# A vision-transformer layer on one core: weights folded in PSUM, the first steps written out for each engine, and another order at the end of the image stage

## The chip, the cores and the metric

The kernel runs on one core of a Trainium2 chip. The metric is the device time of one execution in microseconds, the median of several; less is better.

## The reference

64 images of 196 tokens and 192 channels pass through a patch embedding, an attention block of 12 heads and a feed-forward block in which one of three experts is chosen for each image.

```python
t = (t - mu) * rsqrt(var + EPS) * gamma + beta          # patches of x_cat, five shifted copies summed
h = einsum('bnp,dp->bnd', t, W) + b
q, k, v = layernorm(h) @ qkv_weight.T                    # 12 heads of 16
attn = softmax(layernorm(q) * SCALE @ layernorm(k).T)
h = h + (attn @ v) @ proj_weight.T
y = layernorm(h)
scores = softmax(mean(y, axis=1) @ Wg.T); sel = top_1(scores)
h = h + scores[sel] * (gelu(y @ W1[sel] + b1[sel]) @ W2[sel] + b2[sel])
```

## The kernel before

There are two stages. In the image stage each engine's program handles several images at once at different depths: GpSimd adds the shifted copies, TensorE multiplies, ScalarE squares, exponentiates and makes the high float16 half of each split operand, and VectorE makes the low half, the norms and the transposes. Engines wait for each other through counting semaphores only, so the written order in each engine's list sets the order of the work. Before this stage the qkv weights are centred ("folded") and split into high and low halves by VectorE. A common `step` serves the first ten steps (calls for images that don't exist fall away), the loop, and two steps more; then each engine has a written list for the last images, in which image 63 is `(last, 0)`, 62 is `(last, -1)` and so on, and into which the splitting of the three experts' weights is woven. After it h1 and y2 have gone to DRAM, the gate picks the experts, and the second stage runs the feed-forward block image by image.

Of the kernel before, what the change touches and what calls it, by code (L numbers as in the profile page):

```python
# [82 lines left out]
def build_vit(nc, own, opposite, tokW, tokGamma, tokBeta, tokB, qkvW, projW, gateW, W1, b1, W2, b2, out):  # L83
# [12 lines left out]
    with ExitStack() as ctx:  # L96
        def sem(name):
            return ctx.enter_context(nc.semaphore(name))
# [126 lines left out]

        qkv_gs = Z[:, 0:4 * HEADS].rearrange("p (k g) -> p k g", k=2)
# [12 lines left out]
        weights_high = sem("weights_high")  # L239
        const_ready = sem("const_ready")  # L240
# [119 lines left out]
        def _(sp):  # L360
# [81 lines left out]

            over_images(sp, step)
# [16 lines left out]
            save_h1(last, -1)  # L460
            save_h1(last, 0)
            save_y2(last, 0)
# [51 lines left out]
        def _(pool):  # L514
# [111 lines left out]

            over_images(pool, step)
# [4 lines left out]
            add_cols(last, -2)  # L632
            shift_normed_tokens(last, -4)
            root_normed_tokens(last, -4)
            sum_squares(last, -3)
            root_h1(last, -7)
            add_own(last, -2)
            add_rows(last, -1)
            root_tokens(last, -3)
            add_cols(last, -1)  # L640
            shift_normed_tokens(last, -3)
            root_normed_tokens(last, -3)
            sum_squares(last, -2)
            add_own(last, -1)
            root_h1(last, -6)
            sum_squares(last, -1)
            root_tokens(last, -2)
            add_rows(last, 0)
            shift_normed_tokens(last, -2)
            root_normed_tokens(last, -2)  # L650
            add_cols(last, 0)
            add_own(last, 0)
            root_h1(last, -5)
            root_tokens(last, -1)
            sum_squares(last, 0)
            shift_normed_tokens(last, -1)
            root_normed_tokens(last, -1)
            expert_stack(0)
# [4 lines left out]
            root_h1(last, -3)  # L663
            root_h1(last, -2)
            expert_stack(1)
            root_h1(last, -1)
# [5 lines left out]
        def _(act):  # L672
            def expert_high(e):
                act.wait_ge(experts_in, 16 * (2 * e + 4))
                act.activation(w1_all[:, e, 0], w1_raw.rearrange("p k f -> p (k f)"), ACT.Copy, scale=S_W)
                act.activation(w2_all[:, e, 0], w2_raw.rearrange("p c d -> p (c d)"), ACT.Copy,  # L676
                               scale=S_W).then_inc(high_taken, 1)

# [138 lines left out]

            over_images(act, step)
# [14 lines left out]
            values(last, -4)  # L833
            exps(last, -5, 6)
            exps(last, -5, 7)
            norm_h1(last, -7)
# [3 lines left out]
            high_y2(last, -7)  # L840
            exps(last, -5, 8)
            exps(last, -5, 9)
            keys(last, -4, 0)
            square_x(last, -2)
            exps(last, -5, 10)
            exps(last, -5, 11)
            high_y(last, -3)
            exps(last, -4, 0)
            exps(last, -4, 1)
            keys(last, -4, 1)  # L850
            exps(last, -4, 2)
            square_qk(last, -3, 0)
            exps(last, -4, 3)
            square_qk(last, -3, 1)
            values(last, -3)
            exps(last, -4, 4)
            exps(last, -4, 5)
            exps(last, -4, 6)
            exps(last, -4, 7)
            square_x(last, -1)  # L860
            high_qk(last, -3, 0)
            high_qk(last, -3, 1)
            norm_h1(last, -6)
            exps(last, -4, 8)
            high_a(last, -5)
# [4 lines left out]
            high_y2(last, -6)  # L870
            high_y(last, -2)
            keys(last, -3, 1)
            exps(last, -3, 0)
            exps(last, -3, 1)
            square_qk(last, -2, 0)
            square_qk(last, -2, 1)
            exps(last, -3, 2)
            exps(last, -3, 3)
            values(last, -2)
            exps(last, -3, 4)  # L880
            exps(last, -3, 5)
            expert_high(0)
            exps(last, -3, 6)
            exps(last, -3, 7)
            high_qk(last, -2, 0)
            high_qk(last, -2, 1)
            high_a(last, -4)
            square_x(last, 0)
            norm_h1(last, -5)
            keys(last, -2, 0)  # L890
            exps(last, -3, 8)
            high_y2(last, -5)
            high_y(last, -1)
            keys(last, -2, 1)
            exps(last, -3, 9)
            square_qk(last, -1, 0)
            exps(last, -3, 10)
            exps(last, -3, 11)
            exps(last, -2, 0)
            square_qk(last, -1, 1)  # L900
            exps(last, -2, 1)
            exps(last, -2, 2)
            exps(last, -2, 3)
            exps(last, -2, 4)
            values(last, -1)
            exps(last, -2, 5)
            exps(last, -2, 6)
            high_a(last, -3)
            norm_h1(last, -4)
# [3 lines left out]
            high_y2(last, -4)  # L913
            keys(last, -1, 0)
            exps(last, -2, 8)
            exps(last, -2, 9)
            keys(last, -1, 1)
            exps(last, -2, 10)
            high_y(last, 0)
            exps(last, -2, 11)  # L920
            exps(last, -1, 0)
            exps(last, -1, 1)
            square_qk(last, 0, 0)
            square_qk(last, 0, 1)
            exps(last, -1, 2)
            exps(last, -1, 3)
            expert_high(1)
            exps(last, -1, 4)
            exps(last, -1, 5)
            high_a(last, -2)  # L930
            exps(last, -1, 6)
            exps(last, -1, 7)
            high_qk(last, 0, 0)
            exps(last, -1, 8)
            high_qk(last, 0, 1)
            exps(last, -1, 9)
            norm_h1(last, -3)
            keys(last, 0, 0)
            high_y2(last, -3)
            exps(last, -1, 10)  # L940
            exps(last, -1, 11)
            values(last, 0)
            exps(last, 0, 0)
            exps(last, 0, 1)
            exps(last, 0, 2)
            exps(last, 0, 3)
            keys(last, 0, 1)
            exps(last, 0, 4)
            exps(last, 0, 5)
            exps(last, 0, 6)  # L950
            exps(last, 0, 7)
            high_a(last, -1)
# [6 lines left out]
            expert_high(2)  # L959
            high_a(last, 0)  # L960
            norm_h1(last, -1)
            high_y2(last, -1)
            norm_h1(last, 0)
# [28 lines left out]
        def _(dve):  # L992
# [58 lines left out]
            def prepare_weights():  # L1051

                dve.wait_ge(setup_mm, 2)
                for k in range(2):
                    for sums, cols in ((W, slice(0, 2 * D)), (S[0], slice(2 * D, 3 * D))):
                        self_step(dve.scalar_tensor_tensor(qkv_raw[:, k, cols], sums[:, 0:cols.stop - cols.start], -1.0 / D,
                                                           qkv_raw[:, k, cols], ALU.mult, ALU.add))
# [3 lines left out]
                for k in range(2):  # L1061
                    self_step(dve.scalar_tensor_tensor(
                        qkv_raw[:, k, 0:2 * D].rearrange("p (g e) -> p g e", e=HD),
                        qkv_gs[:, k].unsqueeze(2).to_broadcast([128, 2 * HEADS, HD]), -1.0 / HD,
                        qkv_raw[:, k, 0:2 * D].rearrange("p (g e) -> p g e", e=HD), ALU.mult, ALU.add))
# [55 lines left out]
            def stats_tokens(im, d):  # L1121
                norm_stats(h0[im.slot(d, 4)], h0_ready, bn1, mv1, ln1_stat, im, d)
                if im.stands_at(1 - d):
                    prepare_projection()
                if im.stands_at(2 - d):
                    set_rows()
# [164 lines left out]
            prepare_weights()  # L1291
            dve.wait_ge(patch_weights_ready, 1)
            dve.wait_ge(blanks_ready, BLANKS)
            over_images(dve, step)

            last = Image(dve, B - 1, (B - 1) % 4)
            token_stats(last, -3)
            low_qk(last, -4, 0)
            low_qk(last, -4, 1)
            turn_a(last, -6)  # L1300
            low_y2(last, -7)
            turn_o(last, -5, 1)
            queries(last, -4, 0)
            turn_o(last, -5, 0)
            tokens(last, -3)
            residual(last, -6)
            stats_tokens(last, -3)
            queries(last, -4, 1)
            low_y(last, -3)
            stats_h1(last, -6)  # L1310
            sum_qk(last, -3, 0)
            sum_qk(last, -3, 1)
            root_qk(last, -3, 0)
            root_qk(last, -3, 1)
            turn_o(last, -5, 2)
# [3 lines left out]
            root_qk(last, -3, 5)  # L1319
            root_qk(last, -3, 6)  # L1320
            norm_attn(last, -5)
            root_qk(last, -3, 7)
            root_qk(last, -3, 8)
            root_qk(last, -3, 9)
            root_qk(last, -3, 10)
            norm_qk(last, -3, 0)
            norm_qk(last, -3, 1)
            low_qk(last, -3, 0)
            low_qk(last, -3, 1)
            token_stats(last, -2)  # L1330
            low_a(last, -5)
            queries(last, -3, 0)
            tokens(last, -2)
            turn_o(last, -4, 1)
            turn_o(last, -4, 0)
            queries(last, -3, 1)
            low_y2(last, -6)
            low_y(last, -2)
            turn_a(last, -5)
            turn_o(last, -4, 2)  # L1340
            stats_tokens(last, -2)
# [635 lines left out]
```

## Time and profile before

| | |
|---|---|
| median of 3 runs | 1410.03 us (1409.83 to 1412.27) |
| the profiled execution: time, its span | 1413.09 us, 1411.3 us |
| busy over the span | PE 94%, VectorE 83%, ScalarE 73%, GpSimd 60% |
| 20 to 40 us: PE busy | 9.37 of 20 us, granted clock 0.93, then 0.56 |
| 40 to 60 us: PE busy | 16.35 of 20 us, granted clock 0.96, then 0.70 |
| 600 to 700 us: PE, VectorE busy | 97.14, 87.28 of 100 us |
| 1000 to 1020 us: PE, VectorE, ScalarE busy | 15.66, 16.34, 15.63 of 20 us, granted clock 0.62 |
| 1020 to 1040 us: PE, VectorE, ScalarE busy | 10.09, 9.91, 8.37 of 20 us, granted clock 0.50 |
| ScalarE reading 384 columns from PSUM, mean | 0.49 us |

The profile's times count from the start of the span. PE is TensorE; the granted clock is a share of its full 2.4 GHz. The second stage begins with PE's matrices at 1050.24 us. In the stretch from 0 to 7.5 us all engines wait for the first loads.

### The profile page before, as it was taken

Reading aid. Unit: us, or ns where it says so; the run is one execution under the profiler, and the core shown is the slowest. Engines: PE = TensorE matmul, PEld = TensorE weight load, DVE = VectorE, ACT = ScalarE, POOL = GpSimd, SP = SyncE. Lnnn points to the kernel's source line nnn. Section 1 sums busy time; section 2 is a strip of 40 time slices with the busy share of each in tenths; the row PEclk is TensorE's granted clock in tenths of the full one; section 3 lists DMA queues with packets and bytes.
Section 4 is the critical chain, followed back from the end, with each engine's and each line's share of the span. In section 5 each row is a group of like instructions: output and inputs, shape, how many; then the busy total and the mean of one; then the engine's idle time right before and its main releaser. Section 6 shows DMA issues by size and latency. Waiting matters only on the chain. (4 is left out here: it accounts for less than half of the span.)

```text
span 1411.3 us, 44447 instructions
## 1 busy us (share of the span) xinstructions
PE 1329.8 (94%) x14888; PEld 1114.7 (79%) x14888; DVE 1165.6 (83%) x3393; ACT 1034.6 (73%) x2377; POOL 848.5 (60%) x914
## 2 busy tenths in 40 slices
PE   4899999999999999999999999999849999999998
PEld 3677777777777777777777777777549999999998
DVE  6688888888888888888888888889857777777776
ACT  1578888888888888888888888888735555555554
POOL 6788888888888888888888888896100000000000
PEclk8899999999999999999999999999759999999999
DMA  5243323323323323323322422431222323333232
GB/s 191 75 133 109 129 93 107 126 93 103 130 93 99 134 93 97 136 93 98 135 93 98 135 93 95 138 106 54 64 59 75 89 81 90 86 84 90 83 87 76
DMA packets 76575, 142.66 MB, mean 101 GB/s; under 512 B 10887, under 2 KB 59241, under 8 KB 76491
## 3 DMA queue, kind: packets, MB, share of 16 engines
q1 hardware_dynamic: 76524, 142.02, 31.9%
q8 instruction: 28, 0.46, 0.1%
q14 instruction: 23, 0.19, 0.0%
HBM read 109.86 MB, written 32.11 MB: 101 GB/s over the span
## 5 line engine op out<-in xcount | busy, mean ns | idle before, releaser
L1571 PE MATMUL bank<-arena 128*128 128x196 f16 (+3 forms) x3200 | 381.6, 267 | 7.6 <-DVE arena L1131 4.4
L749 ACT ACTIVATE arena<-bank 98x392 f32<-98x392 f32 x768 | 343.0, 503 | 46.9 <-PE bank L1678 46.2
L1571 PEld LDWEIGHTS bank<-arena 128*128 128x128 f16 (+2 forms) x3200 | 298.6, 109 | 40.2 <-issue 5.6
L1599 PE MATMUL bank<-arena 128*98 128x193 f32 x1536 | 280.6, 332 | 2.8 <-ACT arena L730 1.5
L1599 PEld LDWEIGHTS bank<-arena 128*98 128x98 f32 x1536 | 241.9, 164 | 21.2 <-issue 11.1
L1905 PE MATMUL bank<-arena 128*98 128x192 f16 x2304 | 221.0, 246 | 0.0
L1905 PEld LDWEIGHTS bank<-arena 128*98 128x98 f16 x2304 | 198.8, 124 | 0.0
L548 POOL TENSOR_TENSOR arena<-arena 128x1260 f32<-128x1260 f32 x64 | 182.9, 2858 | 6.6 <-DMA arena<-in_own 6.6
L980 ACT ACTIVATE arena<-arena 128x392 f16<-128x392 f32 x192 | 101.8, 530 | 103.9 <-PE bank L1905 103.8
L567 POOL TENSOR_TENSOR arena<-arena 128x1176 f32<-128x1176 f32 x64 | 172.3, 2692 | 0.5
L1700 PE MATMUL bank<-arena 98*32 98x196 f32 x3072 | 158.7, 339 | 2.6 <-issue 2.5
L1678 PE MATMUL bank<-arena 64*98 64x196 f16 x1536 | 144.0, 266 | 12.1 <-ACT arena L749 5.9
L1678 PEld LDWEIGHTS bank<-arena 64*98 64x98 f16 x1536 | 64.7, 120 | 109.4 <-issue 76.7
L1519 DVE SCALAR_TENSOR_TENSOR arena<-arena 128x392 f16<-128x392 f32 x192 | 102.8, 561 | 48.5 <-ACT arena L980 48.5
L559 POOL TENSOR_TENSOR arena<-arena 128x1176 f32<-128x1176 f32 x64 | 138.2, 2159 | 0.2
L975 ACT ACTIVATE arena<-bank 128x392 f32<-128x392 f32 x192 | 95.5, 498 | 57.0 <-PE bank L1571 57.0
L1700 PEld LDWEIGHTS bank<-arena 98*32 98x32 f32 x3072 | 89.6, 110 | 38.0 <-issue 6.1
L716 ACT ACTIVATE arena<-bank 98x384 f16<-98x384 f32 x256 | 104.7, 494 | 14.2 <-DVE bank L1170 11.5
L1661 PE MATMUL bank<-arena 98*128 98x98 f16 x1536 | 88.8, 208 | 16.6 <-DVE arena L1179 13.9
L703 ACT ACTIVATE arena<-bank 98x384 f32<-98x384 f32 x128 | 62.9, 491 | 50.7 <-PE bank L1571 50.6
L684 ACT ACTIVATE arena<-arena 128x1176 f32<-128x1176 f32 x64 | 78.4, 1225 | 26.5 <-POOL arena L567 26.5
L1661 PEld LDWEIGHTS bank<-arena 98*128 98x128 f16 x1536 | 71.9, 98 | 29.6 <-issue 18.7
(119 smaller groups left out, 2234.2 us busy)
## 6 DMA issues: line engine op xcount, KB each, us to landing
arena<-in_opposite SPq DMA_DIRECT2D x64, 675.0 KB, 4.0
arena<-in_own SPq DMA_DIRECT2D x64, 588.0 KB, 5.4
h_scratch<-arena SPq DMA_DIRECT2D x64, 147.0 KB
arena<-h_scratch SPq DMA_DIRECT2D x64, 147.0 KB
out<-arena SPq DMA_DIRECT2D x64, 147.0 KB
y_scratch<-arena SPq DMA_DIRECT2D x128, 49.0 KB, 4.5
y_scratch<-arena SPq DMA_DIRECT2D x64, 98.0 KB, 4.1
arena<-y_scratch SPq DMA_DIRECT2D x64, 98.0 KB, 2.4
```

Source lines behind the costliest of these rows:

```text
L548: pool.tensor_tensor(row_sum, opp_x[s][:, :, 0:SIDE, :], opp_x[s][:, :, 1:OPP, :], ALU.add).then_inc(rows_added, 1)
L559: pool.tensor_tensor(xcat[s].rearrange("p c (r q) -> p (c r) q", q=SIDE), rows[:, :, 0:SIDE], rows[:, :, 1:OPP], ALU.add).then_inc(cols_ad ...
L567: pool.tensor_tensor(flat, flat, own_x[im.slot(d)], ALU.add).then_inc(xcat_ready, 1)
L716: last = act.activation(dst[:, j].rearrange("p h (b e) -> p h b e", b=4)[:, :, blocks, :], normed[:, n].unsqueeze(2).to_broadcast([T, HEAD ...
L749: last = act.activation(prob[h], S[h % 2][0:T, 0:2 * G], ACT.Exp, scale=HD ** 0.5 / (S_QK * S_QK))
L1519: dve.scalar_tensor_tensor(hidT[m][:, 1], hid[m], S_HID, hidT[m][:, 0], ALU.mult, ALU.subtract).then_inc(hid_split[m], 1)
L1571: last = pe.matmul(dst, left(x_half, w_half, chunk, slice(0, rows)), right(x_half, w_half, chunk, slice(0, rows)), start=(n == 0), stop=(n ...
L1599: last = pe.matmul(X[0:T, j * (D + 1):(j + 1) * (D + 1)], xcat[s][:, c, j * T:(j + 1) * T], tok_full[:, c], start=(c == 0), stop=(c == CB ...
L1661: last = pe.transpose(dst[:, at], st[:, j, h:h + 2, :].rearrange("p h e -> p (h e)"), ident16[0:T, 0:T])
L1678: last = pe.matmul(S[h % 2][0:T, k * G:(k + 1) * G], kT[s][rows, pair, k * T:(k + 1) * T], qT[s][rows, pair, :], start=True, stop=True)
L1700: last = pe.matmul(dst[HW * q:HW * (q + 1), 0:G], val[s][:, k, h], prob[h][:, k * G:(k + 1) * G], start=(k == 0), stop=(k == 1))
L1905: last = pe.matmul(bank[3 + 2 * s + j][0:T, 0:D], hidT[m][:, a, c * G + j * T:c * G + (j + 1) * T], w2_sel[s][:, b, 2 * m + c], start=(m = ...
```

## The change

It does four things. The qkv weights are folded into free PSUM columns, ScalarE takes their high halves from there, and VectorE then makes only the low ones; the bias sum is added afterwards. The first ten steps are written out as a list for each engine. The projection weights are prepared between image 0's statistics and its tokens. The lists of the last images have another order, that of the saves and expert loads included.

```diff
+        folded_qk = (S[1][:, 0:2 * D], Z[:, 4 * HEADS:4 * HEADS + 2 * D])
+        folded_v = (S[0][:, D:2 * D], O[1][:, BLOCKS * 32:BLOCKS * 32 + D])
...
         def over_images(engine, step):
 
-            for n in range(-LEAD_IN, 4):
-                step(Image(engine, n, n % 4))
             with engine.Fori(0, TURNS) as turn:
...
             save_y2(last, -6)
+            save_y2(last, -5)
+            load_expert(1)
             save_h1(last, -5)
-            load_expert(1)
+            save_y2(last, -4)
             save_h1(last, -4)
-            save_y2(last, -5)
-            save_y2(last, -4)
+            save_h1(last, -3)
+            save_h1(last, -2)
+            save_h1(last, -1)
+            load_expert(2)
             save_y2(last, -3)
-            load_expert(2)
-            save_h1(last, -3)
             save_y2(last, -2)
-            save_h1(last, -2)
             save_y2(last, -1)
-            save_h1(last, -1)
+            save_y2(last, 0)
             save_h1(last, 0)
-            save_y2(last, 0)
...
+            first = Image(pool, 0, 0)
+            add_rows(first, 0)
+            add_cols(first, 0)
+            add_rows(first, 1)
+            add_own(first, 0)
+            add_cols(first, 1)
+            sum_squares(first, 0)
+            add_own(first, 1)
+            root_tokens(first, 0)
...
+            def weights_high_half():
+
+                act.wait_ge(weights_folded, 4)
+                for src, cols in ((folded_qk, slice(0, 2 * D)), (folded_v, slice(2 * D, 3 * D))):
+                    for k in range(2):
+                        act.activation(qkv_w[:, 0, k, cols], src[k], ACT.Copy, scale=S_W)
+                    last = act.activation(qkv_w[0:TAIL, 1, 1, cols], src[1][0:TAIL], ACT.Copy, scale=S_W)
+                last.then_inc(fold_high, 1)
...
+            first = Image(act, 0, 0)
+            square_x(first, 0)
+            weights_high_half()
+            high_y(first, 0)
+            square_x(first, 1)
...
-            def prepare_weights():
+            def fold_weights():
 
                 dve.wait_ge(setup_mm, 2)
                 for k in range(2):
-                    for sums, cols in ((W, slice(0, 2 * D)), (S[0], slice(2 * D, 3 * D))):
-                        self_step(dve.scalar_tensor_tensor(qkv_raw[:, k, cols], sums[:, 0:cols.stop - cols.start], -1.0 / D,
-                                                           qkv_raw[:, k, cols], ALU.mult, ALU.add))
+                    self_step(dve.scalar_tensor_tensor(qkv_raw[:, k, 0:2 * D], W[:, 0:2 * D], -1.0 / D,
+                                                       qkv_raw[:, k, 0:2 * D], ALU.mult, ALU.add))
+                    dve.scalar_tensor_tensor(folded_v[k], S[0][:, 0:D], -1.0 / D, qkv_raw[:, k, 2 * D:3 * D],
+                                             ALU.mult, ALU.add).then_inc(weights_folded, 1)
...
-                self_step(dve.tensor_scalar(qkv_w[:, 0], qkv_raw, S_W, None, ALU.mult))
+            def split_weights():
+
+                dve.wait_ge(fold_high, 1)
+                for src, cols in ((folded_qk, slice(0, 2 * D)), (folded_v, slice(2 * D, 3 * D))):
+                    dve.scalar_tensor_tensor(qkv_w[:, 1, 0, cols], src[0], S_W, qkv_w[:, 0, 0, cols],
+                                             ALU.mult, ALU.subtract)
+                    last = dve.scalar_tensor_tensor(qkv_w[TAIL:128, 1, 1, cols], src[1][TAIL:128], S_W,
+                                                    qkv_w[TAIL:128, 0, 1, cols], ALU.mult, ALU.subtract)
+                last.then_inc(weights_ready, 1)
+
+            def add_bias():
+
                 dve.wait_ge(setup_mm, 3)
                 dve.tensor_tensor(tok_bias, Y[0:T, 0:D], tok_b, ALU.add).then_inc(patch_weights_ready, 1)
-                dve.tensor_scalar(qkv_w[0:TAIL, 1, 1], qkv_raw[0:TAIL, 1], S_W, None, ALU.mult)
-                dve.scalar_tensor_tensor(qkv_w[:, 1, 0], qkv_raw[:, 0], S_W, qkv_w[:, 0, 0], ALU.mult, ALU.subtract)
-                dve.scalar_tensor_tensor(qkv_w[TAIL:128, 1, 1], qkv_raw[TAIL:128, 1], S_W, qkv_w[TAIL:128, 0, 1],
-                                         ALU.mult, ALU.subtract).then_inc(weights_ready, 1)
+                dve.wait_ge(patch_weights_ready, 1)
...
+            first = Image(dve, 0, 0)
+            fold_weights()
+            split_weights()
+            add_bias()
+            token_stats(first, 0)
+            prepare_projection()
+            tokens(first, 0)
+            stats_tokens(first, 0)
+            low_y(first, 0)
...
             low_y2(last, -1)
-            expert_low(2, 0)
             residual(last, 0)
             stats_h1(last, 0)
+            expert_low(2, 0)
+            expert_low(2, 1)
             low_y2(last, 0)
-            expert_low(2, 1)
...
+            first = Image(pe, 0, 0)
+            sum_bias()
+            patches_mm(first, 0, 0)
+            patches_mm(first, 0, 1)
+            square_sums(first, 0)
+            turn_y(first, 0)
+            values_mm(first, 0)
+            queries_keys_mm(first, 0, 0)
+            queries_keys_mm(first, 0, 1)
+            patches_mm(first, 1, 0)
```

VectorE's gate code, which is unchanged, begins with waits for the last h1 save (`h1_saved[1]`), for the last y2 halves and for the gate's logits. ScalarE's `high_y2` of an image waits for the y2 saves of the image two before it.

## Rows read from the trace of the kernel before

**Rows 1.** Timeline, 20 to 51 us: start us, us, engine line operation [idle before].
```profile
20.89 3.28 DVE L1066 TENSOR_SCALAR arena<-arena 128x1152 f16<-128x1152 f32 x1
...
27.16 3.12 DVE L1071 SCALAR_TENSOR_TENSOR arena<-arena 64x576 f16<-64x576 f32 x1
...
32.75 1.24 PE L1622 MATMUL bank<-arena 98*128 98x98 f32 x6 [9.02 <-DVE arena L1116]
...
50.63 2.39 DVE L1077 TENSOR_SCALAR arena<-arena 128x576 f16<-128x576 f32 x1
```

**Rows 2.** Timeline, 1013 to 1047 us.
```profile
1013.48 2.16 PE L1714 MATMUL bank<-arena 128*98 128x192 f16 x12
...
1031.31 0.33 ACT L788 ACTIVATE arena<-bank 128x196 f16<-128x196 f32 x1 [1.00 <-PE bank L1727]
...
1041.51 1.35 DVE L1042 SCALAR_TENSOR_TENSOR arena<-arena 128x1152 f16<-128x1152 f32 x1
...
1046.52 0.92 PE L1874 MATMUL bank<-arena 64*98 64x64 f32 x4 [4.80 <-DVE arena L1483]
```

More of the change, by code:

```diff
@@ L441, in step @@
                 save_h1(im, -1)
+            for n in range(-LEAD_IN, 4):
+                step(Image(sp, n, n % 4))
             over_images(sp, step)
@@ new lines, in _ @@
+            square_x(first, 2)
+            exps(first, 0, 2)
+            exps(first, 0, 3)
+            exps(first, 0, 4)
+            values(first, 1)
+            square_qk(first, 1, 0)
+            square_qk(first, 1, 1)
+            exps(first, 0, 5)
+            exps(first, 0, 6)
+            exps(first, 0, 7)
+            high_qk(first, 1, 0)
+            high_qk(first, 1, 1)
+            square_x(first, 3)
+            exps(first, 0, 8)
+            exps(first, 0, 9)
+            keys(first, 1, 0)
@@ new lines, in _ @@
+            exps(first, 0, 10)
+            exps(first, 0, 11)
+            high_y(first, 2)
+            keys(first, 1, 1)
+            exps(first, 1, 0)
+            exps(first, 1, 1)
+            square_qk(first, 2, 0)
+            exps(first, 1, 2)
+            exps(first, 1, 3)
+            square_qk(first, 2, 1)
+            exps(first, 1, 4)
+            exps(first, 1, 5)
+            values(first, 2)
+            exps(first, 1, 6)
+            square_x(first, 4)
+            exps(first, 1, 7)
@@ new lines, in _ @@
+            high_qk(first, 2, 0)
+            high_qk(first, 2, 1)
+            exps(first, 1, 8)
+            exps(first, 1, 9)
+            exps(first, 1, 10)
+            keys(first, 2, 0)
+            exps(first, 1, 11)
+            high_y(first, 3)
+            exps(first, 2, 0)
+            exps(first, 2, 1)
+            keys(first, 2, 1)
+            high_a(first, 0)
+            exps(first, 2, 2)
+            square_qk(first, 3, 0)
+            exps(first, 2, 3)
+            square_qk(first, 3, 1)
@@ new lines, in _ @@
+            values(first, 3)
+            exps(first, 2, 4)
+            exps(first, 2, 5)
+            exps(first, 2, 6)
+            norm_h1(first, 0)
+            high_a(first, 1)
+            exps(first, 2, 7)
+            high_qk(first, 3, 0)
+            high_qk(first, 3, 1)
+            exps(first, 2, 8)
+            exps(first, 2, 9)
+            high_y2(first, 0)
+            keys(first, 3, 0)
+            high_y(first, 4)
+            exps(first, 2, 10)
+            exps(first, 2, 11)
@@ new lines, in _ @@
+            keys(first, 3, 1)
+            square_x(first, 5)
+            exps(first, 3, 0)
+            square_qk(first, 4, 0)
+            exps(first, 3, 1)
+            values(first, 4)
+            square_qk(first, 4, 1)
+            norm_h1(first, 1)
+            exps(first, 3, 2)
+            exps(first, 3, 3)
+            exps(first, 3, 4)
+            exps(first, 3, 5)
+            high_a(first, 2)
+            high_qk(first, 4, 0)
+            high_qk(first, 4, 1)
+            exps(first, 3, 6)
@@ L818, in _ @@
+            exps(first, 3, 7)
+            square_x(first, 6)
+            keys(first, 4, 0)
+            exps(first, 3, 8)
+            exps(first, 3, 9)
+            high_y2(first, 1)
             over_images(act, step)
@@ L941, in _ @@
             exps(last, -1, 11)
+            keys(last, 0, 0)
             values(last, 0)
@@ new lines, in _ @@
+            root_qk(first, 0, 0)
+            root_qk(first, 0, 1)
+            root_qk(first, 0, 2)
+            root_qk(first, 0, 3)
+            root_qk(first, 0, 4)
+            root_qk(first, 0, 5)
+            root_qk(first, 0, 6)
+            root_qk(first, 0, 7)
+            root_qk(first, 0, 8)
+            root_qk(first, 0, 9)
+            root_qk(first, 0, 10)
+            norm_qk(first, 0, 0)
+            norm_qk(first, 0, 1)
+            token_stats(first, 1)
+            low_qk(first, 0, 0)
@@ new lines, in _ @@
+            low_qk(first, 0, 1)
+            queries(first, 0, 0)
+            tokens(first, 1)
+            stats_tokens(first, 1)
+            queries(first, 0, 1)
+            low_y(first, 1)
+            sum_qk(first, 1, 0)
+            sum_qk(first, 1, 1)
+            root_qk(first, 1, 0)
+            root_qk(first, 1, 1)
+            root_qk(first, 1, 2)
+            root_qk(first, 1, 3)
+            root_qk(first, 1, 4)
+            root_qk(first, 1, 5)
+            root_qk(first, 1, 6)
@@ new lines, in _ @@
+            root_qk(first, 1, 7)
+            root_qk(first, 1, 8)
+            root_qk(first, 1, 9)
+            root_qk(first, 1, 10)
+            norm_qk(first, 1, 0)
+            norm_qk(first, 1, 1)
+            token_stats(first, 2)
+            low_qk(first, 1, 0)
+            low_qk(first, 1, 1)
+            tokens(first, 2)
+            turn_o(first, 0, 1)
+            stats_tokens(first, 2)
+            queries(first, 1, 0)
+            turn_o(first, 0, 0)
+            low_y(first, 2)
@@ new lines, in _ @@
+            queries(first, 1, 1)
+            set_rows()
+            sum_qk(first, 2, 0)
+            sum_qk(first, 2, 1)
+            turn_o(first, 0, 2)
+            root_qk(first, 2, 0)
+            root_qk(first, 2, 1)
+            root_qk(first, 2, 2)
+            root_qk(first, 2, 3)
+            root_qk(first, 2, 4)
+            root_qk(first, 2, 5)
+            root_qk(first, 2, 6)
+            root_qk(first, 2, 7)
+            root_qk(first, 2, 8)
+            root_qk(first, 2, 9)
+            root_qk(first, 2, 10)
@@ new lines, in _ @@
+            norm_qk(first, 2, 0)
+            norm_qk(first, 2, 1)
+            low_qk(first, 2, 0)
+            low_qk(first, 2, 1)
+            token_stats(first, 3)
+            norm_attn(first, 0)
+            tokens(first, 3)
+            queries(first, 2, 0)
+            turn_o(first, 1, 1)
+            turn_o(first, 1, 0)
+            stats_tokens(first, 3)
+            queries(first, 2, 1)
+            low_y(first, 3)
+            low_a(first, 0)
+            turn_a(first, 0)
+            sum_qk(first, 3, 0)
@@ new lines, in _ @@
+            sum_qk(first, 3, 1)
+            root_qk(first, 3, 0)
+            turn_o(first, 1, 2)
+            root_qk(first, 3, 1)
+            root_qk(first, 3, 2)
+            root_qk(first, 3, 3)
+            residual(first, 0)
+            root_qk(first, 3, 4)
+            stats_h1(first, 0)
+            root_qk(first, 3, 5)
+            root_qk(first, 3, 6)
+            norm_attn(first, 1)
+            root_qk(first, 3, 7)
+            root_qk(first, 3, 8)
+            root_qk(first, 3, 9)
@@ new lines, in _ @@
+            root_qk(first, 3, 10)
+            norm_qk(first, 3, 0)
+            norm_qk(first, 3, 1)
+            low_a(first, 1)
+            token_stats(first, 4)
+            low_qk(first, 3, 0)
+            low_qk(first, 3, 1)
+            tokens(first, 4)
+            turn_a(first, 1)
+            queries(first, 3, 0)
+            low_y2(first, 0)
+            turn_o(first, 2, 1)
+            turn_o(first, 2, 0)
+            queries(first, 3, 1)
+            low_y(first, 4)
+            residual(first, 1)
@@ new lines, in _ @@
+            stats_tokens(first, 4)
+            stats_h1(first, 1)
+            turn_o(first, 2, 2)
+            sum_qk(first, 4, 0)
+            norm_attn(first, 2)
+            sum_qk(first, 4, 1)
+            root_qk(first, 4, 0)
+            root_qk(first, 4, 1)
+            root_qk(first, 4, 2)
+            root_qk(first, 4, 3)
+            root_qk(first, 4, 4)
+            root_qk(first, 4, 5)
+            root_qk(first, 4, 6)
+            root_qk(first, 4, 7)
+            root_qk(first, 4, 8)
@@ new lines, in _ @@
+            root_qk(first, 4, 9)
+            root_qk(first, 4, 10)
+            norm_qk(first, 4, 0)
+            norm_qk(first, 4, 1)
+            low_a(first, 2)
+            low_qk(first, 4, 0)
+            low_qk(first, 4, 1)
+            token_stats(first, 5)
+            turn_a(first, 2)
+            tokens(first, 5)
+            queries(first, 4, 0)
+            turn_o(first, 3, 1)
+            low_y2(first, 1)
+            queries(first, 4, 1)
+            low_y(first, 5)
+            residual(first, 2)
@@ new lines, in _ @@
+            stats_tokens(first, 5)
+            turn_o(first, 3, 0)
+            stats_h1(first, 2)
+            sum_qk(first, 5, 0)
+            sum_qk(first, 5, 1)
+            root_qk(first, 5, 0)
+            root_qk(first, 5, 1)
+            root_qk(first, 5, 2)
+            root_qk(first, 5, 3)
+            root_qk(first, 5, 4)
+            turn_o(first, 3, 2)
+            norm_attn(first, 3)
+            root_qk(first, 5, 5)
+            root_qk(first, 5, 6)
+            root_qk(first, 5, 7)
@@ L1294, in _ @@
+            root_qk(first, 5, 8)
+            root_qk(first, 5, 9)
+            root_qk(first, 5, 10)
+            norm_qk(first, 5, 0)
+            norm_qk(first, 5, 1)
+            low_a(first, 3)
             over_images(dve, step)
             last = Image(dve, B - 1, (B - 1) % 4)
-            token_stats(last, -3)
             low_qk(last, -4, 0)
             low_qk(last, -4, 1)
+            token_stats(last, -3)
+            queries(last, -4, 0)
+            tokens(last, -3)
+            low_y2(last, -7)
@@ L1300, in _ @@
+            low_y(last, -3)
+            queries(last, -4, 1)
             turn_a(last, -6)
-            low_y2(last, -7)
+            stats_tokens(last, -3)
             turn_o(last, -5, 1)
[L1303 to L1310, printed above, removed]
             sum_qk(last, -3, 0)
             sum_qk(last, -3, 1)
+            turn_o(last, -5, 0)
@@ L1414, in _ @@
             root_qk(last, 0, 3)
-            turn_o(last, -2, 2)
             root_qk(last, 0, 4)
@@ L1586, in _, with sum_bias @@
             last.then_inc(setup_mm, 1)
-            for c in range(CB):
-                last = pe.matmul(Y[0:T, 0:D], beta_cols[:, c], tok_raw[:, c], start=(c == 0), stop=(c == CB - 1))
-            last.then_inc(setup_mm, 1)
+            def sum_bias():
+                for c in range(CB):
+                    last = pe.matmul(Y[0:T, 0:D], beta_cols[:, c], tok_raw[:, c], start=(c == 0), stop=(c == CB - 1))
+                last.then_inc(setup_mm, 1)
             @of_image
@@ new lines, in _ @@
+            scores(first, 0, 0)
+            turn_y(first, 1)
+            scores(first, 0, 1)
+            values_mm(first, 1)
+            scores(first, 0, 2)
+            queries_keys_mm(first, 1, 0)
+            queries_keys_mm(first, 1, 1)
+            patches_mm(first, 2, 0)
+            scores(first, 0, 3)
+            patches_mm(first, 2, 1)
+            square_sums(first, 2)
+            weigh(first, 0, 0)
+            weigh(first, 0, 1)
+            turn_qk(first, 1, 0)
+            scores(first, 0, 4)
@@ new lines, in _ @@
+            scores(first, 0, 5)
+            turn_y(first, 2)
+            turn_qk(first, 1, 1)
+            scores(first, 1, 0)
+            weigh(first, 0, 2)
+            queries_keys_mm(first, 2, 0)
+            scores(first, 1, 1)
+            queries_keys_mm(first, 2, 1)
+            scores(first, 1, 2)
+            values_mm(first, 2)
+            weigh(first, 1, 0)
+            scores(first, 1, 3)
+            patches_mm(first, 3, 0)
+            square_sums(first, 3)
+            patches_mm(first, 3, 1)
@@ new lines, in _ @@
+            scores(first, 1, 4)
+            turn_qk(first, 2, 0)
+            scores(first, 1, 5)
+            weigh(first, 1, 1)
+            turn_y(first, 3)
+            scores(first, 2, 0)
+            turn_qk(first, 2, 1)
+            weigh(first, 1, 2)
+            scores(first, 2, 1)
+            queries_keys_mm(first, 3, 0)
+            queries_keys_mm(first, 3, 1)
+            values_mm(first, 3)
+            project_mm(first, 0)
+            scores(first, 2, 2)
+            patches_mm(first, 4, 0)
@@ new lines, in _ @@
+            scores(first, 2, 3)
+            patches_mm(first, 4, 1)
+            square_sums(first, 4)
+            scores(first, 2, 4)
+            turn_y2(first, 0)
+            weigh(first, 2, 0)
+            weigh(first, 2, 1)
+            turn_qk(first, 3, 0)
+            turn_y(first, 4)
+            scores(first, 2, 5)
+            turn_qk(first, 3, 1)
+            project_mm(first, 1)
+            weigh(first, 2, 2)
+            scores(first, 3, 0)
+            queries_keys_mm(first, 4, 0)
@@ new lines, in _ @@
+            values_mm(first, 4)
+            queries_keys_mm(first, 4, 1)
+            scores(first, 3, 1)
+            patches_mm(first, 5, 0)
+            scores(first, 3, 2)
+            patches_mm(first, 5, 1)
+            scores(first, 3, 3)
+            square_sums(first, 5)
+            weigh(first, 3, 0)
+            turn_qk(first, 4, 0)
+            scores(first, 3, 4)
+            turn_y2(first, 1)
+            weigh(first, 3, 1)
+            turn_y(first, 5)
+            scores(first, 3, 5)
@@ L1755, in _ @@
+            turn_qk(first, 4, 1)
+            project_mm(first, 2)
+            scores(first, 4, 0)
+            queries_keys_mm(first, 5, 0)
+            queries_keys_mm(first, 5, 1)
+            scores(first, 4, 1)
+            values_mm(first, 5)
+            scores(first, 4, 2)
             over_images(pe, step)
@@ L1857, in _ @@
             scores(last, 0, 5)
+            weigh(last, 0, 1)
             project_mm(last, -1)
```

342 lines of the change are left out of this document (196 added, 146 removed).

## The prediction

> In the loop TensorE is the bound (busy 97% between 600 and 700 us), and the change leaves the loop alone. It acts on two thin stretches: the first 60 us, and about 980 to 1050 us, before the expert stage.
>
> Start. TensorE stands 9.0 us for image 0's tokens, behind the weight preparation on VectorE, whose two slowest operations take 3.28 and 3.12 us while GpSimd is busy [rows 1]. Sources in PSUM and six ScalarE pieces of 0.4 to 0.5 us replace them, and should end the preparation near 26 instead of 30.3 us. The projection weights' 2.39 and 0.76 us move from image 1 into the room before image 0's tokens, so these gain only about 2.5 us; image 1's chain then gains those 3.1 us as well. GpSimd now adds image 1's rows ahead of image 0's own pixels, which returns a little. I count 4 us saved.
>
> End. Here the chain project, normalize, turn, split runs once an image, some 9 us each: project at 1013.48, image 63's sums at 1040.26. Earlier steps for image 60 can start it 2 us sooner. But expert 2's load now follows image 62's h1 save, and image 61's y2 saves follow that load; image 62's ScalarE halves, at 1031.31, need their buffer and may wait 2 us. At the very end 2.9 us of expert halves leave the way ahead of the gate, which VectorE had blocked from 1041.51 to 1044.47, with TensorE idle 4.80 us [rows 2]. Yet VectorE also waits for the last h1 save, which now follows the last three y2 saves: about 1.5 us later than before. I count nothing net.
>
> Sum: 1410.0 - 4 = 1406 us. The strongest way to slower: the saves queue behind the expert load and hold up the end chain by 6 us, with 2 us more behind the last h1 save, against 4 us saved at the start: 1414 us.
>
> I predict 1406 us, range 1399 to 1412; faster by over 0.2% with chance 0.62, within 0.2% 0.21, slower 0.17.

## The result

The changed kernel is slower.

| | median | runs |
|---|---|---|
| before | 1410.99 us | 4 (1409.83 to 1412.27) |
| changed | 1420.02 us | 4 (1418.48 to 1422.63) |
| ratio | 1.0063 | 95% interval 1.0045 to 1.0081 |

The profiled execution of the changed kernel took 1422.63 us with a span of 1420.8 us; that of the kernel before took 1413.09 us with 1411.3 us. The share of busy time hardly differs (PE 94% in both, VectorE 82% for 83%), so the page alone doesn't say where 9.5 us went. Four points, read from the timelines, say more. The third, called image 56's split below, is the moment when ScalarE begins the high half of image 56's attention, one of the last images of the loop:

| profiled execution | GpSimd's first add | image 0's tokens reach TensorE | high half of image 56's attention | first matrices of the expert stage |
|---|---|---|---|---|
| before | 8.84 | 32.75 | 922.34 | 1050.24 |
| changed | 11.80 | 33.75 | 927.25 | 1060.07 |

Between these points the changed kernel differs by -1.96 us (21.95 for 23.91), +3.91 us (893.50 for 889.59) and +4.92 us (132.82 for 127.90). Another 2.96 us lie ahead of the first add, in the landing of the first loads, and the traces below show that this varies from execution to execution. Behind the last point the changed kernel is 0.33 us shorter (360.73 us for 361.06), which gives the 9.5 us. The loop has a period of four images in both; an image takes about 15.1 us in both (high halves in ScalarE's timeline at 912.17 and 927.25 in the changed kernel).

The start. Timeline of the changed kernel, which answers [rows 1]: start us, us, engine line operation [idle before, and who ended it].

```profile
26.79 0.56 DVE L1234 SCALAR_TENSOR_TENSOR arena<-bank,arena 128x384 f16<-128x384 f32 x1 [2.90 <-ACT arena L735]
...
28.31 0.36 DVE L1236 SCALAR_TENSOR_TENSOR arena<-bank,arena 64x192 f16<-64x192 f32 x1
...
29.80 1.76 DVE L1249 TENSOR_SCALAR arena<-arena 128x576 f16<-128x576 f32 x1
...
33.75 1.24 PE L1962 MATMUL bank<-arena 98*128 98x98 f32 x6 [4.56 <-DVE arena L1288]
...
48.18 1.14 PE L2001 MATMUL bank<-arena 98*128 98x98 f16 x12 [2.67 <-DVE arena L1347]
```

The new low halves take 0.36 to 0.56 us each where the old operations took up to 3.28 us, and TensorE stands 4.56 us for image 0's tokens instead of 9.02 us. That is no gain of 4.5 us: its own products for image 0 now end at 29.19 us instead of 23.72, and counted from the first add the tokens come 1.96 us earlier. At 48.18 TensorE stands 2.67 us for image 0's normed queries, where the kernel before stood 0.64 us:

```profile
45.64 0.68 PE L1661 MATMUL bank<-arena 98*128 98x98 f16 x12 [0.64 <-DVE arena L1179]
```

The end. Timeline of the changed kernel, which answers [rows 2].

```profile
1031.09 0.43 SPq L367 DMA_DIRECT2D arena<-in_W  x1
...
1031.57 9.71 SPq L401 DMA_DIRECT2D y_scratch<-arena  x9
...
1034.10 0.56 PE L2067 MATMUL bank<-arena 98*128 98x98 f32 x4 [3.06 <-ACT arena L826]
1038.17 0.33 ACT L847 ACTIVATE arena<-bank 128x196 f16<-128x196 f32 x1 [4.12 <-DMA y_scratch<-arena]
...
1039.65 2.13 PE L2054 MATMUL bank<-arena 128*98 128x192 f16 x12 [4.99 <-DVE arena L1422]
...
1043.46 0.92 DVE L1198 SCALAR_TENSOR_TENSOR arena<-arena 128x768 f16<-128x768 f32 x1
1043.63 0.81 POOL L601 TENSOR_TENSOR arena<-arena 98x2 f32<-98x2 f32 x1 [1.42 <-DVE arena L1264]
...
1044.73 1.23 POOL L606 TENSOR_TENSOR arena<-arena 98x2 f32<-98x2 f32 x1
...
1045.41 1.36 DVE L1203 SCALAR_TENSOR_TENSOR arena<-arena 128x1152 f16<-128x1152 f32 x1
...
1046.04 0.78 POOL L608 TENSOR_TENSOR arena<-arena 98x2 f32<-98x2 f32 x1
...
1052.01 0.57 SPq L388 DMA_DIRECT2D h_scratch<-arena  x1
1054.30 0.15 DVE L1811 TENSOR_SCALAR arena<-bank 64x3 f32<-64x3 f32 x1 [4.12 <-DMA h_scratch<-arena]
...
1056.35 0.92 PE L2312 MATMUL bank<-arena 64*98 64x64 f32 x4 [6.03 <-DVE arena L1821]
```

Two rows now name a DMA that writes to DRAM. L847 makes image 62's y2 high half: TensorE's transposes were issued at 1034.10 and were 0.56 us long, and ScalarE begins at 1038.17, once image 60's y2 save has landed. In SyncE's list that save stands behind image 62's h1 save and expert 2's load (L367), so its first part was issued only at 1031.57, 6.6 us before ScalarE began. L1811 is the gate's first operation: it begins at 1054.30, when image 63's h1 save, issued at 1052.01, has landed. In the kernel before it began at 1044.47 and waited only for VectorE's own expert halves.

GpSimd's four short operations ahead of image 63's normalization now run beside VectorE's splitting of expert 2's weights (L1198 to L1203), and three of them are longer than in the kernel before:

```profile
1036.77 0.20 POOL L597 TENSOR_TENSOR arena<-arena 98x2 f32<-98x2 f32 x1 [6.86 <-DVE arena L1092]
...
1037.26 0.69 POOL L602 TENSOR_TENSOR arena<-arena 98x2 f32<-98x2 f32 x1
...
1038.03 0.20 POOL L604 TENSOR_TENSOR arena<-arena 98x2 f32<-98x2 f32 x1
```

### The profile page after: what moved, and what is told of

The parts are those of the page before. It is cut to its first block and busy times, and to the rows that moved or that the text cites. A ratio compares the mean times of both kernels' runs of the same rounds, so it can differ in the third digit from the quotient of the medians.

```text
span 1420.8 us, 44452 instructions
## 1 busy us (share of the span) xinstructions
PE 1334.0 (94%) x14888; PEld 1118.4 (79%) x14888; DVE 1158.6 (82%) x3393; ACT 1033.3 (73%) x2383; POOL 849.6 (60%) x914
```

## The experiments

Each kernel was timed against the kernel before. The lines of their milestones are in one table at the end of this section.

### The changed start with the old end

All end lists, those of the saves included, are the old ones; the start is the new one.

```diff
...
             low_y2(last, -1)
+            expert_low(2, 0)
             residual(last, 0)
             stats_h1(last, 0)
-            expert_low(2, 0)
-            expert_low(2, 1)
             low_y2(last, 0)
+            expert_low(2, 1)
...
```

> The changed start (weights folded in PSUM, written first steps) with the whole end order of before, saves included. The two traces put the loss in two halves: the loop's images come 4.9 us later after the new start, and another 4.9 us are lost between the loop and the expert stage. Theory A, both halves are real: this kernel is about 4 to 5 us over the kernel before, near 1415 us, and its end stretch is as long as before's. Theory B, the start's 4.9 us belong to that one execution, in which image 0's first load landed 3 us later: this kernel is within 1 to 2 us of before, near 1411 us, and the whole loss is the end's.

Measured: 1414.45 us against 1410.12 us, ratio 1.0026 (1.0012 to 1.0040). Its stretch from image 56's split to the expert stage is 127.93 us, the old length. So the new start is slower in itself, by some 3.7 us (0.0026 of 1410), and theory B falls. Its profiled execution began its first add at 9.34 us and ended in 1412.89 us, lower than its median: single executions can't be compared by their time alone.

### The changed kernel with the old order of saves and loads

```diff
...
-            save_h1(last, -3)
-            save_h1(last, -2)
-            save_h1(last, -1)
-            load_expert(2)
             save_y2(last, -3)
+            load_expert(2)
+            save_h1(last, -3)
             save_y2(last, -2)
+            save_h1(last, -2)
             save_y2(last, -1)
-            save_y2(last, 0)
+            save_h1(last, -1)
             save_h1(last, 0)
+            save_y2(last, 0)
```

> The changed kernel with one thing undone: SyncE's list of the last saves and expert loads is that of before; all compute orders stay new. Theory A, the order of the saves is what the end loses: image 62's high halves no longer wait for image 60's y2 save (ScalarE idle 4.1 us there), the gate no longer waits for the last h1 save (4.1 us), and the kernel comes 4 to 5 us under the changed one, near 1415 us. Theory B, the new compute order of the last images or the granted clock is the cause: the two DMA waits go, but the time stays within 1.5 us of 1420 us.

Measured: 1413.31 us against 1410.12 us, ratio 1.0016 (1.0000 to 1.0032), where the changed kernel has 1.0063. Its timeline:

```profile
1035.02 0.33 ACT L847 ACTIVATE arena<-bank 128x196 f16<-128x196 f32 x1 [1.00 <-PE bank L2067]
...
1047.30 0.15 DVE L1811 TENSOR_SCALAR arena<-bank 64x3 f32<-64x3 f32 x1 [0.27 <-PE bank L2308]
...
1054.08 2.28 PE L1909 MATMUL bank<-arena 128*128 128x196 f16 x13 [3.81 <-DMA arena<-y_scratch]
```

Both waits on saves are gone, and the stretch from image 56's split to the expert stage is 127.31 us instead of 132.82. Theory A holds, with 5.5 us in the traces. The new compute order of the last images, kept here, shows no cost and no gain: the five kernels with the whole old end have between 126.19 and 127.93 us in the table below.

### The kernel before with the new weight preparation alone

The first steps are the common step, the end is old.

```diff
...
+            fold_weights()
+            split_weights()
+            add_bias()
+            for n in range(-LEAD_IN, 4):
+                step(Image(dve, n, n % 4))
...
```

> The kernel before with the new weight preparation alone (folded in PSUM, high halves on ScalarE, bias added last); the first steps are the common step and the end is old. Theory A, the written lists are what the start loses (values ahead of queries and keys, image 1's own rows on GpSimd ahead of image 0's root): this kernel is faster than before by 1 to 3 us, near 1408.5 us, image 0's tokens about 2 us earlier. Theory B, the preparation in PSUM itself is slower: 1413 us or more, and image 0's tokens no earlier than 31.95 us.

Measured: 1409.06 us against 1410.12 us, ratio 0.9988 (0.9975 to 1.0001). Image 0's tokens reach TensorE 21.43 us after the first add (before: 23.91), and the way from there to image 56 is as long as before (889.33 and 889.59 us). Timeline of this kernel:

```profile
26.45 0.56 DVE L1097 SCALAR_TENSOR_TENSOR arena<-bank,arena 128x384 f16<-128x384 f32 x1 [1.95 <-ACT arena L693]
...
34.27 1.24 PE L1664 MATMUL bank<-arena 98*128 98x98 f32 x6 [5.26 <-DVE arena L1151]
...
47.17 0.68 PE L1703 MATMUL bank<-arena 98*128 98x98 f16 x12
```

TensorE doesn't wait at all for image 0's normed queries (47.17). The preparation in PSUM gives its 2.5 us in the trace. The two executions' loads landed at different times, but counted from VectorE's first folding operation instead, the tokens come after 13.51 us for 16.05 us, which is 2.5 us as well. The time doesn't contradict it, though its interval just reaches 1. "No earlier than 31.95 us" was a poor test in absolute terms, as this execution's first add began 4 us later than that of the kernel before. Theory B falls.

### Two saves moved in the changed kernel

```diff
+            save_y2(last, -3)
             save_h1(last, -2)
             save_h1(last, -1)
             load_expert(2)
-            save_y2(last, -3)
             save_y2(last, -2)
             save_y2(last, -1)
-            save_y2(last, 0)
             save_h1(last, 0)
+            save_y2(last, 0)
```

> The changed kernel with two saves moved and nothing else: image 60's y2 save goes ahead of image 61's h1 save (so ahead of image 62's h1 save and of expert 2's load), and image 63's h1 save goes ahead of its y2 save. Expert 2's load stays late. Theory A, the waits for these two saves are the end's loss: ScalarE's 4.1 us before image 62's halves and VectorE's 4.1 us before the gate go, and the stretch from image 56's split in the attention to the expert stage's first matrices shrinks from 132.8 us to about 127 or 128, near the 127.3 of the kernel with all saves old; the time falls to near 1414 us. Theory B, the late load of expert 2 is the cost: the two waits go, but the stretch stays above 130.5 us and the time above 1416.5 us.

Measured: 1415.54 us against 1411.36 us, ratio 1.0038 (1.0024 to 1.0053). Its timeline:

```profile
1029.32 0.43 SPq L367 DMA_DIRECT2D arena<-in_W  x1
...
1033.28 0.33 ACT L847 ACTIVATE arena<-bank 128x196 f16<-128x196 f32 x1 [1.00 <-PE bank L2067]
...
1035.64 1.48 ACT L725 ACTIVATE arena<-arena 128x1536 f16<-128x1536 f32 x1 [1.62 <-DMA arena<-in_W]
...
1045.95 0.15 DVE L1811 TENSOR_SCALAR arena<-bank 64x3 f32<-64x3 f32 x1 [0.27 <-PE bank L2308]
...
1052.47 5.09 PE L1909 MATMUL bank<-arena 128*128 128x196 f16 x40 [3.55 <-DMA arena<-y_scratch]
```

Expert 2's load is as late as in the changed kernel, yet the stretch is 127.49 us, 5.3 us shorter: theory A. In the traces the two saves alone carry the end's loss; the late load costs ScalarE 1.62 us at a place where it had room. The times bear this out less well. Against the kernel before, the changed kernel's 1.0063 falls by 0.0025 here, about 3.5 us, and by 0.0047, about 6.6 us, with all saves old. The intervals of the two overlap, so the times don't rule out that the late load costs something as well.

### Queries and keys ahead of the values

The changed start with the old end, and for images 0 and 1 the products in the old order on TensorE and ScalarE.

```diff
...
             turn_y(first, 0)
-            values_mm(first, 0)
             queries_keys_mm(first, 0, 0)
             queries_keys_mm(first, 0, 1)
+            values_mm(first, 0)
...
```

> The changed start with the old end, and for images 0 and 1 TensorE multiplies queries and keys ahead of the values, ScalarE squares them ahead of scaling the values, as the common step had it. Theory A, values first is what the written lists lose: TensorE's 2.77 us wait for image 0's normed queries falls under 1 us, and the loop comes 2 us or more earlier against the first load's landing (image 56's split in the attention 914.2 us after the first GpSimd addition with values first, 913.5 in the kernel before, 910.8 with the new weights and the common steps); time near 1412. Theory B, the loss lies elsewhere in the lists: the loop comes within 1 us of 914.2.

Measured: 1411.79 us against 1411.36 us, ratio 1.0013 (0.9998 to 1.0027). TensorE's wait, in the kernel with values first and the old end, and then in this one:

```profile
45.16 0.68 PE L2001 MATMUL bank<-arena 98*128 98x98 f16 x12 [2.77 <-DVE arena L1347]
```

```profile
48.95 0.68 PE L2001 MATMUL bank<-arena 98*128 98x98 f16 x12 [1.99 <-DVE arena L1347]
```

The wait falls to 1.99 us, not under 1. The loop comes at 913.16 us after the first add instead of 914.18, which is 1.0 us, on the border of the two theories. The ratio moved the same way, from 1.0026 to 1.0013, with intervals that overlap. So by these measures the order of the values is at most a part of what the lists lose, and this run doesn't settle it; the clock, below the table of milestones, says more.

### GpSimd alone on the common step

```diff
             first = Image(pool, 0, 0)
-            add_rows(first, 0)
-            add_cols(first, 0)
-            add_rows(first, 1)
-            add_own(first, 0)
...
+            for n in range(-LEAD_IN, 4):
+                step(Image(pool, n, n % 4))
```

> The changed start with the old end, and GpSimd alone back on the common step, so that image 0's own pixels are added ahead of image 1's rows; the other engines keep the written lists. Theory A, GpSimd's order is what the lists lose: image 56's split in the attention comes at least 2 us earlier than the 914.2 us after the first GpSimd addition; time near 1412. Theory B, it lies in the lists of TensorE, ScalarE and VectorE: within 1 us of 914.2, or later, time 1414 or more.

Measured: 1428.75 us against 1411.36 us, ratio 1.0124 (1.0104 to 1.0144). Timeline of this kernel:

```profile
42.43 0.70 POOL L595 TENSOR_TENSOR arena<-arena 98x2 f32<-98x2 f32 x1
...
43.25 0.73 ACT L747 ACTIVATE arena<-bank,arena 98x192 f32<-98x192 f32 x2 [6.77 <-POOL arena L595]
43.87 0.87 ACT L720 ACTIVATE arena<-bank 98x384 f32<-98x384 f32 x2
44.13 1.12 PE L1897 MATMUL bank<-arena 128*98 128x193 f32 x4 [3.03 <-ACT arena L747]
```

Image 56's split comes 929.72 us after the first add, 15.5 us later than with the written list. Theory A falls: GpSimd's new order is no loss that can be taken back by itself. ScalarE's list scales the values (L747) ahead of squaring queries and keys (L720), and that scale is a root made by GpSimd (L595). With GpSimd on another order the root comes late, and the squares and TensorE's next image wait behind it. The lists of the engines belong together, and mixing them measures the mismatch, not GpSimd's order.

### All milestones

Microseconds, from the timelines of the profiled executions.

| kernel | first add | first add to image 0's tokens | tokens to image 56's split | split to expert stage | ratio of times |
|---|---|---|---|---|---|
| before | 8.84 | 23.91 | 889.59 | 127.90 | 1 |
| changed | 11.80 | 21.95 | 893.50 | 132.82 | 1.0063 |
| new start, old end | 9.34 | 22.29 | 891.89 | 127.93 | 1.0026 |
| changed, old saves | 12.04 | 21.94 | 892.79 | 127.31 | 1.0016 |
| new weights alone | 12.84 | 21.43 | 889.33 | 126.19 | 0.9988 |
| changed, two saves moved | 8.79 | 23.10 | 893.09 | 127.49 | 1.0038 |
| new start, queries first, old end | 12.68 | 22.27 | 890.89 | 126.32 | 1.0013 |
| new start, GpSimd on the common step, old end | 11.49 | 22.14 | 907.58 | 127.91 | 1.0124 |

The whole difference between the kernels on the way from image 0's tokens to image 56's split lies ahead of image 4. From the high half of image 4's attention to that of image 56's every kernel needs 787.3 to 787.8 us, so the loop is untouched. Ahead of it TensorE has the same work in all of them, 951 products in each trace. The views by windows from image 0's tokens to image 4's high half, for the kernel before, the changed kernel, the one with the new start and the old end, and the one with queries first; the columns are stretch, its length, busy us of PE, PE's weight loads, VectorE, ScalarE and GpSimd (instructions), granted clock, DMA share, GB/s:

```profile
32.75:134.89 102.14, 92.66 (x951) 71.56 (x952) 80.62 (x269) 72.82 (x168) 84.10 (x82) 0.94 0.34 112
```

```profile
33.75:139.98 106.23, 97.08 (x951) 74.82 (x952) 78.08 (x267) 73.31 (x168) 83.33 (x82) 0.88 0.33 109
```

```profile
31.63:135.95 104.32, 95.06 (x951) 73.37 (x952) 78.07 (x267) 73.42 (x168) 83.45 (x82) 0.91 0.33 112
```

```profile
34.95:138.03 103.08, 92.40 (x951) 70.97 (x952) 77.72 (x267) 73.11 (x169) 83.42 (x82) 0.94 0.35 113
```

The written lists don't make TensorE wait longer over this stretch: outside its busy time it has 9.15 us in the changed kernel and 9.48 us in the kernel before. It is busy 4.42 us longer on the same products, at a lower granted clock. The kernels with the old saves and with two saves moved lie between (96.10 and 96.30 us busy, clock 0.89), and the one with the new weights alone is like the kernel before (92.11 us, 0.95). Between 35 and 40 us after image 0's tokens the granted clock is 0.50 to 0.53, the level of 1.2 GHz, in all four kernels with the written lists unaltered, and 1.00, the level of 2.4 GHz, in the kernel before, the one with the new weights alone and the one with queries first. In the 5 us ahead of that, TensorE was busy for 3.2 to 3.6 us in the four and for 3.8, 3.8 and 3.6 us in the three. With queries first the busy time is back at 92.40 us, and 1.2 us more of waiting than before is left. Each of these is one execution, so this is an association in seven traces and not yet a cause shown; why the clock falls there isn't shown.

## Why the prediction was wrong

The prediction gave 1406 us for a kernel that took 1420.02 us against 1410.99 us, and it missed the sign.

- **The main cause of the slower kernel is the order of the last saves, at about 5 us.** The y2 save of image 60 was put behind expert 2's load and the h1 saves of images 61 and 62, and the h1 save of image 63 behind its y2 save. ScalarE then stood 4.12 us ahead of image 62's y2 halves for the first to land, and VectorE stood 4.12 us ahead of the gate for the second. From the high half of image 56's attention, near the end of the loop, to the expert stage's first matrices the changed kernel needed 132.82 us, the kernel before 127.90. With only those two saves moved forward it was 127.49 us, and the ratio to the kernel before fell from 1.0063 to 1.0038; with the whole old order of saves and loads it was 127.31 us and 1.0016. Five kernels with the whole old end had 126.19 to 127.93 us, so 5 us is clear of what varies there.
- **"Saves behind the expert load may cost 2 us, the last h1 save 1.5 us": the mechanism was right, the sizes were too small.** In the traces the changed kernel's image 62 halves began 110.92 us after the high half of image 56's attention, against 108.30 us with the two saves moved: 2.6 us. The gate began 127.05 us after it, against 120.97 us: 3.5 us more for the h1 save. 0.8 us were given back, since with the two saves moved the expert stage waits 3.55 us for its own loads from DRAM. The 1.5 us for the h1 save are about the time in which the three y2 saves ahead of it are issued (1.75 us in the changed kernel). Its landing comes on top, 2.29 us from issue to gate, and it stands against a gate that no longer waits for VectorE's 2.9 us of expert halves.
- **"Nothing net at the end" failed, and this is the step that cost most.** The forecast set 2 us of an earlier start and the 2.9 us freed ahead of the gate against the saves. With the saves out of the way and the new compute order kept, the stretch was 127.31 and 127.49 us in two kernels, within the 126.19 to 127.93 us of the old end, so no gain from these two shows. Part of the 2.9 us was paid back on GpSimd: three of its short operations ahead of image 63's normalization took 0.81, 1.23 and 0.78 us while VectorE split expert 2's weights, where the kernel before had 0.20, 0.69 and 0.20 us. From VectorE's statistics to the normalization, 3.31 us passed instead of 1.57. The Trainium skill, "SBUF — State Buffer", section "SBUF: two separate sides", says that VectorE with two SBUF inputs and GpSimd lock a shared port against each other for a whole instruction. By that rule these operations wait out the weights' splitting, which has two such inputs. The trace agrees: they are 0.5 to 0.6 us longer, and the first and the last of the three end at 1044.44 and 1046.82 us, within 0.1 us of the end of a splitting operation (1044.38 and 1046.77 us).
- **"Image 0's tokens gain about 2.5 us" held for the preparation alone, and not for the changed kernel.** With the new weight preparation alone they came 21.43 us after GpSimd's first add instead of 23.91 us, and the kernel took 1409.06 us against 1410.12 us (0.9988, interval 0.9975 to 1.0001). With the written lists they came after 21.94 to 23.10 us, a gain of 0.8 to 2.0 us. GpSimd's new order was to return a little, and that price was too small where the loads land early. In the changed kernel with two saves moved, whose first add began at 8.79 us like the 8.84 us before, the preparation ended at 26.82 us instead of 30.28, as forecast (near 26). The tokens still reached TensorE only 0.86 us earlier (31.89 for 32.75 us), since GpSimd took up image 0's root only at 29.34 us, behind image 1's additions, though VectorE had been ready for it at 28.02 us; GpSimd had stood 2.59 us for image 1's load, whose rows the new order adds ahead of image 0's own pixels.
- **"Image 1's chain then gains 3.1 us more, 4 us saved at the start in all" failed, and this is the step that turned the sign at the start.** The changed start with the old end took 1414.45 us against 1410.12 us (1.0026, 1.0012 to 1.0040). The written lists of the first steps lose more than the preparation gains: from image 0's tokens to image 56 the four kernels with the lists unaltered needed 891.89 to 893.50 us, and the two with the common step 889.33 and 889.59 us, which is 2.3 to 4.2 us. The forecast looked at one stage of VectorE and took the lists for neutral. The loss lies wholly ahead of image 4's attention, and it is TensorE's clock: to there TensorE was busy 95.06 to 97.08 us on the products that took 92.66 us before, at a granted clock of 0.88 to 0.91 for 0.94, and stood no longer than before (9.15 to 9.26 us for 9.48). In the lists the values are multiplied ahead of queries and keys, and TensorE waited 2.77 us for image 0's normed queries, where the kernel before waited 0.64 us. Putting queries and keys first shortened that wait to 1.99 us, brought the clock back to 0.94 and the busy time to 92.40 us, and the way to image 56 to 890.89 us. This points to the order of the values, but the time of that kernel (1.0013, 0.9998 to 1.0027) isn't clear of the 1.0026 with values first, and why the clock falls stays open. GpSimd alone on the common step gave 1428.75 us, as its root for the values then came too late for ScalarE's list, so GpSimd's order can't be judged by itself.

So the loss is made of about 5 us for two saves and 2.3 to 4.2 us for the written lists, with 0.8 to 2.0 us of earlier tokens against them. In the traces of the changed kernel and the kernel before these parts sum to 6.9 us (4.92 + 3.91 - 1.96), and 2.96 us more lie in the landing of the first loads. By the ratios of times the saves cost 6.6 us (1.0063 - 1.0016 of 1410; 3.5 us by the kernel with two saves moved) and the start 3.7 us, each with an uncertainty of 2 us or more. That the 9.0 us between the medians exceed the 6.9 us of the traces' parts is within that uncertainty, and how much of it is the loads' landing can't be told.

## What to carry to other kernels

A save is not off the critical path because nothing reads it soon: what reuses its buffer waits until it has landed, and it is issued only after everything that stands ahead of it in the same engine's list. Before moving a save, list who waits for its semaphore, here ScalarE two images later and the gate, and count its landing, not its issue. And a preparation that ends earlier is worth only what the order behind it lets through: time it alone, without a rewritten schedule, as here the one gained and the other lost. When a stretch grows, compare TensorE's busy time for the same products before looking for a wait: here the start's loss was clock and not waiting.

## What the runs showed of the hardware

- The first loads landed at very different times for the same instructions. SyncE issued the first image's two loads at 2.15 and 2.62 us in the traces of the kernel before and of the changed kernel, and GpSimd's first add, which waits for them, began at 8.84 us in one and at 11.80 us in the other; over eight kernels it began between 8.79 and 12.84 us. This is as large as the effects sought here, and points later in the trace are best counted from it. The times spread accordingly: 29 runs of the kernel before, beside the first three experiments, went from 1407.96 to 1416.36 us.
- The granted clock in the first steps differed between executions of the same start code. From image 0's tokens to image 4's attention its mean was 0.91, 0.89, 0.89 and 0.88 in the four kernels with the written lists, and the stretch took 104.32, 105.31, 105.56 and 106.23 us in that order. TensorE's busy time accounts for it (95.06, 96.10, 96.30 and 97.08 us): the products are the same, and part of them ran at 1.2 GHz.
- The same holds for the thin stretch at the end. From image 56's attention to the expert stage the old end took 127.90, 127.93 and 127.91 us at a mean granted clock of 0.82, and 126.19 and 126.32 us at 0.85. So 1.7 us there come and go between executions, though the code of that stretch is the same.
- A save to DRAM is slow to be done. The last h1 save of the changed kernel was issued at 1052.01 us for 0.57 us, and the gate that waits for it began at 1054.30 us, 2.29 us after the issue began. The Trainium skill, "DMA: Bandwidth & Descriptors", section "Anatomy of one DMA — SWDGE (gpsimd) path", puts a fixed 2.0 us or so on a transfer, most of it the receipt of the last write at its target. It says so of transfers issued by GpSimd, and this save was SyncE's; the 2.29 us are of the same size, and no run here separates the receipt from the rest.
